# Expert up products 512 tokens wide, with the last 32 tokens of an expert in column groups

**Trace summary.** One profiled execution on the slowest core, in us unless ns is written; L12 is line 12 of the kernel. 1 busy time (PEld: TensorE's weight loads), 2 busy tenths in 40 slices (PEclk: granted clock), 3 DMA queues, 4 the chain that ended last, 5 costly groups with the idle time before them and its releaser, 6 DMA issues.

```text
span 1083.1 us, 19729 instructions; the slowest of 8 cores (1070.0 to 1083.1 us)
## 1 busy us (share of the span) xinstructions
PE 1015.7 (94%) x7787; PEld 594.9 (55%) x7787; DVE 338.1 (31%) x530; ACT 375.4 (35%) x456; POOL 219.5 (20%) x244
## 2 busy tenths in 40 slices
PE   5687679979999999999999999999999999999996
PEld 2332256735656466655556466646565566647762
DVE  5943611215121521134221611152212511162321
ACT  3757724100534134521444045413353054401110
POOL 4320331211211231112112131123021121211111
PEclk8989879989999999999999999999999999999998
DMA  9699698997998959875997879695997699597721
GB/s 273 197 234 255 101 161 157 158 209 161 208 223 176 179 120 200 172 119 139 218 211 159 191 130 199 131 182 136 252 168 151 159 180 186 106 195 163 193 78 59
DMA packets 79138, 186.57 MB, mean 172 GB/s; under 512 B 7583, under 2 KB 7839, under 8 KB 79007
## 3 DMA queue, kind: packets, MB, share of 16 engines
q0 software_dynamic: 65024, 146.72, 71.3%
q1 hardware_dynamic: 14016, 38.50, 10.8%
HBM read 250.44 MB, written 38.86 MB: 267 GB/s over the span
## 4 chain that ended last, share of the span: by engine, by line
PE 85%; DMA 9%; DVE 2%; issue 2%; ACT 1%; POOL 1%; SPq 0%; DVEq 0%; POOLq 0%; ACTq 0%
PE psum L795 44%; PE psum L809 21%; PE psum L677 7%; PE psum L691 5%; DMA y<-s_ring 3%; DMA s_ring<-wexp 3%; PE psum L784 2%; PE psum L702 2%; DMA xn_rows<-s_wr 2%; PE psum L823 1%; PE psum L704 1%; DMA s_ring<-x 1%; PE psum L667 0%; POOL s_moe L421 0%; DVE s_yg L1193 0%
## 5 line engine op out<-in xcount | busy, mean ns | idle before, releaser
L795 PE MATMUL psum<-s_xT,s_ring 128*128 128x272 bf16 x4096 | 513.0, 280 | 0.8 <-DVE s_xT L1276 0.8
L795 PEld LDWEIGHTS psum<-s_xT,s_ring 128*128 128x128 bf16 x4096 | 384.5, 98 | 133.4 <-issue 64.8
L1443 ACT ACTIVATE s_Eb<-psum 128x1024 bf16<-128x1024 f32 x256 | 258.9, 1026 | 121.0 <-PE psum L679 121.0
L1309 DVE TENSOR_TENSOR s_moe<-s_rl,psum 128x544 bf16<-128x544 bf16 x128 | 92.3, 721 | 503.8 <-PE psum L795 503.8
L809 PE MATMUL psum<-s_ring,s_moe 128*128 128x512 bf16 x1024 | 229.6, 383 | 6.8 <-DMA s_ring<-wexp 6.8
L1483 ACT ACTIVATE s_rl<-psum 128x544 bf16<-128x544 f32 x128 | 80.0, 625 | 430.7 <-PE psum L795 430.7
L809 PEld LDWEIGHTS psum<-s_ring,s_moe 128*128 128x128 bf16 x1024 | 98.6, 98 | 130.6 <-issue 17.9
L677 PE MATMUL psum<-s_qt,s_P 64*128 64x512 bf16 x256 | 98.3, 390 | 2.5 <-ACT s_cs L1461 1.6
L679 PE MATMUL psum<-s_qt,s_kk 64*128 64x512 bf16 x256 | 98.5, 391 | 0.0
L1193 DVE SCALAR_TENSOR_TENSOR s_yg<-psum,s_wl,s_yg 128x1024 f32<-128x1024 f32 x32 | 41.0, 1282 | 137.2 <-PE psum L809 137.0
L444 POOL DMA_INDIRECT y<-s_yg,s_lsts x32 | 31.6, 988 | 212.0 <-DVE s_yg L1193 212.0
(11 more groups left out here) (180 smaller groups left out, 531.2 us busy)
## 6 DMA issues: line engine op xcount, KB each, us to landing
s_ring<-wg POOLq DMA_DIRECT2D x32, 1024.0 KB, 16.5
s_ring<-wp POOLq DMA_DIRECT2D x32, 1024.0 KB, 23.9
s_ring<-wexp POOLq DMA_DIRECT2D x32, 1024.0 KB, 23.7
s_ring<-x SPq DMA_DIRECT2D x16, 512.0 KB, 13.5
y<-s_ring SPq DMA_DIRECT2D x16, 512.0 KB, 18.3
s_yg<-y SPq DMA_DIRECT2D x16, 512.0 KB, 13.8
y<-s_yg SPq DMA_DIRECT2D x16, 512.0 KB, 7.3
xn_rows<-s_moe SPq DMA_DIRECT2D x16, 256.0 KB, 19.2
```

The source lines that it names most:

```text
L795: mm = t.matmul(bank(2 * k + th, HC), wt[:, c % 4, (ft % 8) * 128:(ft % 8 + 1) * 128], S["xT"][:, c, th * HC:(th + 1) * HC], start=(c == 0 ...
L1309: v.tensor_tensor(hT[:, ft, :].rearrange("p (a b) -> p a b", a=2), S["rl"][:, n % 2, :].rearrange("p (a b) -> p a b", a=2), slot(k).rearra ...
L1443: s.activation(out=S["Eb"][:, n2 % 4, :], in_=slot(WHERE[("S", n2)]), func=AF.Exp, scale=SC).then_inc(m["s_ex"], 1)
```

**Old kernel.**

| What | Value |
|---|---|
| time, median of 3 runs | 1087.79 us (1084.1 to 1088.07) |
| the profiled execution: time, span | 1084.71 us, 1083.1 us |
| spans of the 8 cores | 1070.0 to 1083.1 us |
| TensorE busy | 1015.7 us, 94% of the span |
| gate and up products (line 795) | 4096 of 128x272, 44% of the chain that ended last, idle before them 0.8 us |
| down products (line 809) | 1024 of 128x512, 21% of that chain, idle before them 6.8 us |
| adding a down result to the output rows (VectorE, line 1193) | 32, 1282 ns each |
| granted clock and DMA share, 145 to 262 us (expert 0) | 0.94, 1.00 |
| the same, 384 to 506 us (expert 2) | 1.00, 0.77 |

**Computes.**

```python
xn = _layernorm(x, axis=-1)
x = x + attn(xn) + ffn(xn)
# the ffn, D = 1024, E = 8, FF = 2048, K = 2:
g = jax.nn.relu(jnp.einsum('btd,edf->btef', x, wg))
p = jnp.einsum('btd,edf->btef', x, wp)
all_out = jnp.einsum('btef,efd->bted', g * p, wo)
gathered = jnp.take_along_axis(all_out, topk_idx[..., None], axis=2)
return x + jnp.sum(gathered * topk_gates[..., None], axis=2)
```

**Modification.** The gate and up products of a slice take the first 512 tokens as one product for each chunk, into the two banks of one PSUM slot; the score pairs of a key tile follow both, one behind the other, and may take any of three slots. The last 32 tokens are computed twice an expert, after slices 7 and 15, by `up_rest`: `xT`'s 32 columns are the stationary side in four column groups, 1024 features of the gate and of the up weights the moving side. ScalarE applies the relu to the gate half, VectorE multiplies (`rest_product`), and in the middle of the first down product four transposes (`hidden_rest`) bring the result into the form of `hT`. A weight slot is refilled after `up_rest` rather than after the last gate or up product that reads it.

```diff
-HC = CAP // 2
+TC = 512
         for ft in range(16):
-            use(("G", e, ft), (0, 1) if u is not None else (0, 1, 2))
+            g, p = ("G", e, ft), ("P", e, ft)
+            use(p, (0, 1, 2))
+            where[g], before[g] = where[p], before[p]
+            if before[p] is not None and before[p][0] == "P":
+                before[g] = ("G",) + before[p][1:]
             if ft < len(kts):
-                use(("S", 32 * u + 2 * kts[ft]), (2,))
-            use(("P", e, ft), (0, 1) if u is not None else (0, 1, 2))
-            if ft < len(kts):
-                use(("S", 32 * u + 2 * kts[ft] + 1), (2,))
+                for p in range(2):
+                    use(("S", 32 * u + 2 * kts[ft] + p), (0, 1, 2))
+            if ft % 8 == 7:
+                use(("R", e, ft // 8), (0, 1, 2))
...
             use(("O", e, q), (0, 1, 2))
+            if q == 0:
+                use(("H", e), (0, 1, 2))
...
-                        g.wait_ge(m["t_p" if gp else "t_g"], 16 * (e - 1) + 8 * hf + 8)
+                        g.wait_ge(m["t_r"], 2 * (e - 1) + hf + 1)
...
-                    for th in range(2):
-                        mm = t.matmul(bank(2 * k + th, HC), wt[:, c % 4, (ft % 8) * 128:(ft % 8 + 1) * 128],
-                                      S["xT"][:, c, th * HC:(th + 1) * HC], start=(c == 0), stop=(c == 7))
+                    mm = t.matmul(bank(2 * k + i), wt[:, c % 4, (ft % 8) * 128:(ft % 8 + 1) * 128], S["xT"][:, c, 0:TC],
+                                  start=(c == 0), stop=(c == 7))
                 mm.then_inc(m[sem], 1)
+
+            def up_rest(e, hf):
+                k = take(("R", e, hf))
+                for c in range(8):
+                    for g4 in range(4):
+                        wt = ring[:, 4 * hf + 2 * (g4 // 2) + c // 4, :].rearrange("p (c f) -> p c f", c=4)
+                        mm = t.matmul(pb[32 * g4:32 * g4 + 32, 2 * k * 512:(2 * k + 1) * 512], S["xT"][:, c, TC:CAP],
+                                      wt[:, c % 4, (g4 % 2) * 512:(g4 % 2 + 1) * 512], start=(c == 0), stop=(c == 7))
+                mm.then_inc(m["t_r"], 1)
+
+            def hidden_rest(e):
+                k = take(("H", e))
+                t.wait_ge(m["v_rr"], 2 * e + 2)
+                for b in range(4):
+                    mm = t.transpose(bankb(2 * k)[:, b * 128:(b + 1) * 128], S["hr"][:, b * 128:(b + 1) * 128], S["eyeb"])
+                mm.then_inc(m["t_hr"], 1)
 
             def down(e, q):
...
                         t.wait_ge(m["v_h"], 16 * e + f + 1)
+                        if f == 8:
+                            hidden_rest(e)
...
             def down_rest(e, q):
...
+                t.wait_ge(m["v_hr"], e + 1)
...
                     up(e, ft, 0, "G", "t_g")
+                    up(e, ft, 1, "P", "t_p")
                     if ft < len(kts):
                         scores(u, kts[ft], 0)
-                    up(e, ft, 1, "P", "t_p")
-                    if ft < len(kts):
                         scores(u, kts[ft], 1)
                     if 0 < ft <= len(kts):
                         values(u, kts[ft - 1])
+                    if ft % 8 == 7:
+                        up_rest(e, ft // 8)
...
+            def rest_product(e, hf):
+                o = WHERE[("R", e, hf)] * 1024
+                hr = S["hr"][64 * hf:64 * hf + 64, :]
+                v.wait_ge(m["s_rr"], 2 * e + hf + 1)
+                v.tensor_tensor(hr, hr, pb[64:128, o:o + 512], ALU.mult).then_inc(m["v_rr"], 1)
+
+            def hidden_rest(e):
+                v.wait_ge(m["t_hr"], e + 1)
+                v.tensor_copy(hT[:, :, TC:CAP].rearrange("p (b k) t -> p k b t", k=4),
+                              bankb(2 * WHERE[("H", e)], 512).rearrange("p (k b t) -> p k b t", k=4, b=4)
+                              ).then_inc(m["v_hr"], 1)
...
+                    if ft % 8 == 7:
+                        hf = ft // 8
+                        s.wait_ge(m["t_r"], 2 * e + hf + 1)
+                        s.activation(out=S["hr"][64 * hf:64 * hf + 64, :], in_=bank(2 * WHERE[("R", e, hf)])[0:64, :],
+                                     func=AF.Relu).then_inc(m["s_rr"], 1)
```

More of the change, by code:

```diff
@@ L45 @@
              + ["t_pre", "t_tr", "t_pj", "t_tm", "t_q", "t_s", "t_pv", "t_uz", "t_gt", "t_wp",
-                "t_x", "t_g", "t_p", "t_o", "t_wf", "t_y",
+                "t_x", "t_r", "t_hr", "s_rr", "v_rr", "v_hr", "t_g", "t_p", "t_o", "t_wf", "t_y",
                 "v_pre", "v_st", "v_nm", "v_tr", "v_tm", "v_q", "v_uz", "v_rz", "v_un", "v_g", "v_t",
@@ L151, in plan @@
         for ft in range(16):
-            use(("G", e, ft), (0, 1) if u is not None else (0, 1, 2))
+            g, p = ("G", e, ft), ("P", e, ft)
[3 more added lines that the diff above has]
+                before[g] = ("G",) + before[p][1:]
             if ft < len(kts):
-                use(("S", 32 * u + 2 * kts[ft]), (2,))
-            use(("P", e, ft), (0, 1) if u is not None else (0, 1, 2))
-            if ft < len(kts):
-                use(("S", 32 * u + 2 * kts[ft] + 1), (2,))
+                for p in range(2):
+                    use(("S", 32 * u + 2 * kts[ft] + p), (0, 1, 2))
+            if ft % 8 == 7:
+                use(("R", e, ft // 8), (0, 1, 2))
             if e == 0 and ft in WFT:
-                use(("W", WFT.index(ft)), (0, 1))
+                use(("W", WFT.index(ft)), (0, 1, 2))
             for i in projected(e, ft):
-                use(("Y", i), (0, 1))
+                use(("Y", i), (0, 1, 2))
         for q in range(5):
             use(("O", e, q), (0, 1, 2))
+            if q == 0:
+                use(("H", e), (0, 1, 2))
             if q == 2 and next_unit(e) is not None:
@@ L196, in freed @@
         return "v_x", 5 * i + use[2] + 1
+    if k == "R":
+        return "v_rr", 2 * i + use[2] + 1
+    if k == "H":
+        return "v_hr", i + 1
     if k == "G":
@@ L242, in build_nc @@
             ("moe", [128, 16 * D], BF16), ("ring", [128, NW, 4096], BF16),
-            ("rl", [128, 2, CAP], BF16),
+            ("rl", [128, 2, TC], BF16), ("hr", [128, TC], BF16),
         ]:
@@ L1308, in _ @@
                     v.wait_ge(m["t_p"], n + 1)
[L1309 to L1312, removed]
+                    v.tensor_tensor(hT[:, ft, 0:TC], S["rl"][:, n % 2, :], bank(2 * k + 1), ALU.mult).then_inc(m["v_h"], 1)
+                    if ft % 8 == 7:
+                        rest_product(e, ft // 8)
                     if e == 0 and ft in WFT:
@@ L1482, in _ @@
                         s.wait_ge(m["v_h"], n - 1)
-                    s.activation(out=S["rl"][:, n % 2, :].rearrange("p (a b) -> p a b", a=2),
-                                 in_=slot(k).rearrange("p (a b) -> p a b", a=2)[:, :, 0:HC], func=AF.Relu
-                                 ).then_inc(m["s_relu"], 1)
+                    s.activation(out=S["rl"][:, n % 2, :], in_=bank(2 * k), func=AF.Relu).then_inc(m["s_relu"], 1)
                     if ft < len(kts):
```

**Predicted.** TensorE was taken to set the end, without gaps from expert 1 on. Savings of 53 us less 34 added gave 19 us, about 2 of it hidden in expert 0, leaving 17 to 19: 1069 us, between 1061 and 1081.

**Effect.** New time over old: 0.986, so faster.

The changed kernel takes 1071.84 us (median), the kernel before 1086.84 us beside it: a ratio of 0.986, with an interval of 0.983 to 0.9891, so 15 us less. One of its four runs took 1223.98 us, with the cores of one die at a lower clock (0.82), and is left out of the ratio; the other three took 1070.23 to 1072.93 us. The profiled execution took 1070.74 us, its longest span is 1069.2 us (core 4).

A forecast was written before the change was run, and what follows sets the result against it.

The forecast's parts named there:

- A score pair between up products: In each of 104 steps, bringing the two score pairs together was to save TensorE some 0.19 us, 20 us.
- Products 512 wide: In gate, up and down stages' rows: a gate and up pair was to save about 0.26 us, over 128 pairs 33 us.
- the transposes: In the down stage, four transposes an expert, an estimate of 0.4 us, were to add 3 us.
- The rest products run four abreast: Twice an expert, column-group products at 0.22 us per four; sixteen rounds cost 3.5 us an expert, 28 us in all.
- The second token tile of the next expert waits: One more PSUM slot taken, so this tile waits for VectorE's addition, perhaps 0.4 us an expert, 3 us.
- Expert 0 waits for output weights anyway: In expert 0, 30 us in the chain of waits for output weights was to hide about 2 us of the gain.
- its slower case: Late weight slots or the rest's chain holding the down stage: 3 us an expert more than gained, 1095 us; slower had chance 0.06.
- weight slots refilled late: Slots freed only behind the rest products; one of two ways to the slower end, 3 us an expert more than gained.

**Why the prediction was right, and which term was off.**

The main cause: of the two things the change does in a slice, setting the two score pairs of a key tile back to back brings the time. That alone, with products still 272 wide and no rest products, took 1070.35 us where the whole change takes 1071.84 and the kernel before 1087. The wide products with the pairs left apart took 1098.26 us. Against the pairs alone, the wide products with their rest products gave 3.4 us in experts 1 to 6 and took 4.7 us in expert 0 (means over the cores).

The prediction was 1069 us in a range of 1061 to 1081; 1071.84 was measured. Point by point:

- *A score pair between up products costs TensorE some 0.19 us that a pair behind a pair does not; 104 of them, 20 us.* Right. The row of a pair shows 0.32 us to the next up product, but 0.22 us to a second pair, and the products ahead of a pair give up 0.09. With the pairs together alone the gain was 17 us: 15.4 us in the six experts with 16 key tiles, where 96 times 0.19 is 18.2. That kernel's up products waited 3.4 us in all for VectorE to free a PSUM slot, which the changed kernel's do not. The Trainium skill's page "TensorEngine Tiling (Array Packing)", section "Key Properties", says that a change of tiling mode, not of tile alone, drains TensorE. The trace agrees: the up products use all 128 rows, the score pairs 64 of them, and each crossing shows about a tenth of a microsecond.
- *Products 512 wide save 0.26 us in each of 128 slices, 33 us, and the rest products give 28 of it back, the transposes and a wait 6 more.* Right as a balance close to nothing. With the width alone and the pairs apart, expert 2's slices took 81.0 us, before the change 81.1, and its down stage 0.8 us more. Most of the 0.26 us is no saving: by the rows of 272 and 512 columns (0.117 and 0.217 us) a column costs 0.42 ns, so the 32 columns taken out of 16 chunks are 0.21 us, and they come back as rest products. What is left, some 0.05 us a slice, is about 3 ns for each of 16 products fewer. The Trainium skill's page "TensorE: Matmul & The Clock Gate", section "Wait — 56ns, not 53.3ns?", puts a fixed 2.5 ns on each product at the full clock; the rows here agree within about 2 ns (272 columns at 2.4 GHz are 113 ns, 512 are 213).
- *The rest products run four abreast, 3.5 us an expert.* Right: 32 of them take 1.85 us, twice an expert.
- *The second token tile of the next expert waits for the addition of a down result, 0.4 us.* Right: 0.50 us in expert 2, 4.1 us in seven experts, of which the wait in expert 0 has 1.2.
- *Expert 0 waits for output weights anyway, and hides about 2 us of the gain.* This is the term that was mis-sized. Expert 0 did not merely hide its gain, it became 4.4 us longer (117.89 to 122.25 us, mean of the cores). Experts 1 to 6 gained 3.0 to 3.4 us each (expert 2: 115.05 to 111.97), 18.7 us in all, and expert 7, which has no score pairs, nothing; less the 4.4 us in expert 0 that is 14.3, and 15.0 were measured. With the loads so ordered that expert 0 lasted alike in both kernels (129.8 and 129.3 us), the change was worth 20.0 us.

One sum of the prediction does not fit its words: its slower case, 1095 us, is 3 us for each of eight experts set against a gain of 17 us, not 3 us beyond what is gained.

What held expert 0: its DMA queue runs nearly empty until the first half of its weight slots is free, since no load may be issued before, and everything down to the output weights and the gathered rows then lines up behind expert 1's loads. The change frees those slots behind the rest products, so the load went 1.4 us later although the slices are shorter. The stretches of the changed kernel (busy us of TensorE's products and weight loads, VectorE, ScalarE and GpSimd, then granted clock, DMA share and GB/s) and of the kernel with wide products and the pairs apart show the gap; a slot comes free at about 187 and 191 us:

```profile
182.50:186.50 4.00, 4.00 (x57) 1.63 (x55) 0.69 (x1) 2.00 (x4) 0.00 (x0) 1.00 0.27 101
186.50:190.50 4.00, 4.00 (x28) 1.60 (x24) 1.95 (x3) 1.17 (x2) 3.10 (x4) 1.00 0.30 31
```

```profile
184.00:188.00 4.00, 4.00 (x26) 1.31 (x23) 0.64 (x1) 1.84 (x3) 0.00 (x0) 1.00 0.38 140
188.00:192.00 4.00, 3.93 (x52) 1.82 (x49) 1.11 (x3) 1.29 (x2) 1.33 (x2) 1.00 0.00 0
```

The kernel before has such a gap too (a DMA share of 0.27 and 0.36 from 180.5 to 188.5 us); in the changed kernel it stands later. In the kernel with the score pairs together alone, holding that load back by 6.0 us lengthened expert 0 by 6.2 us. By that measure 1.4 us of the 4.4 are the later load; in the changed kernel itself this was not tried. Of the rest, 0.5 us is the longer way from the first down product to expert 1 (40.8 us against 40.3), and about 2.5 us are weights that land later after their issue; why, was not settled.

The prediction had named the mechanism, weight slots refilled late, as its way to a slower kernel, and feared it in every expert at 3 us. It came only where the queue was the limit: from expert 1 on the gate and up products show no wait for weights at all.

**What to carry to other kernels.**

Read the price of a crossing between two kinds of products from their start times, not from their lengths, and put products of one kind together before changing their sizes: here that reorder alone took as little time as the whole change. When a last reader moves behind other work, ask which transfer waits for that reader, and whether the queue is empty meanwhile; in the one stage that is bound by transfers a load held back by 6.0 us made the stage 6.2 us longer. Before moving a load ahead of others, look at what it waits for itself: the loads behind it in its queue wait with it. Here four loads that had gone at 38 us went at 56 behind one that waited, and the kernel took 12 us more.

**What the runs showed of the hardware that was not expected.**

A wait for transfers costs TensorE its clock as well. After standing 9.28 us for output weights in the changed kernel, it ran at half pace:

```profile
230.39 3.57 PE L838 MATMUL psum<-s_ring,s_moe 128*128 128x512 bf16 x8 [9.28 <-DMA s_ring<-wexp]
236.16 3.57 PE L838 MATMUL psum<-s_ring,s_moe 128*128 128x512 bf16 x8 [2.19 <-DMA s_ring<-wexp]
...
225.00:240.00 15.00, 7.42 (x21) 2.69 (x22) 0.00 (x0) 0.00 (x0) 0.00 (x0) 0.50 1.03 230
```

Eight products, from the start of the first to the end of the last, take 3.57 us where eight of the same width take 1.90 in a slice of the kernel with wide products and the pairs apart. The granted clock was 1.00 from 215 to 221 us, when TensorE was busy throughout, 0.94 from 221 to 225, when it had stopped, and 0.50, the level of 1.2 GHz, from 225 to 240 (last row). The kernel before ran at 0.50 there as well (230 to 235 us). And in expert 0 of the two kernels with wide products the first down product, which waits for weights, started 1.5 to 1.7 us later than the later issue of the loads accounts for, against the kernel with the pairs together alone.
